# Four convolutions of a fused image kernel: four stages through DRAM, or one stream of row groups on 32x32 tiles of TensorE

## The edit

The four stages become one stream over 64 groups of eight rows (four pairs of rows). A partition is now (image, row of the pair, channel) or (pair, row of the pair, channel): 32 partitions hold one pair of rows of one image. Each matmul uses a 32 x 32 tile, and a convolution takes two of them per output pair and column tap. The convolutions 1 and 3 take partitions by image and leave them by pair ("across"), 2 and 4 go back ("along"). The blend, the hidden rows and the middle rows stay in SBUF in rings; DRAM is read for the two arrays of the blend and written for the output. The matmuls of convolutions 1, 2 and those of 3, 4 share one four-bank PSUM tile each. Every DMA touches 16 partitions. A group takes 4 x 96 matmuls, 24,576 in the program, which the profile would list as 49,152.

```diff
+PAIRS_A_GROUP = 4
+TAPS_X = 3
+def conv_chain(nc, src, mix_with, dst, weights, bias, edge):
     P = 128
+    Q = 32
     B, C, HP, W = src.shape
...
+    PAD = (HP - dst.shape[2]) // 2
+    G4 = PAIRS_A_GROUP
+    GROUPS = dst.shape[2] // (2 * G4)
+    LAST = GROUPS
+    RING = 4 * G4
+    LOADS = 16 * 2 * B
...
+        w_sb = sb("w", [P, 4, 2, TAPS_X, Q])
+        b_sb = sb("b", [P, 4])
+        e_sb = sb("e", [P, 6])
+        us = sb("us", [P, 4, G4, W])
+        xs = sb("xs", [P, 4, G4, W])
+        image = sb("image", [P, RING, W + 2])
+        hidden = sb("hidden", [P, 2, B, W + 2])
+        middle = sb("middle", [P, RING, W + 2])
+        deep = sb("deep", [P, 2, B, W + 2])
+        outs = sb("outs", [P, 2, G4, W])
+        ps = [ctx.enter_context(nc.psum_tensor(f"chain_ps{k}", [P, 4, W], F32)) for k in range(2)]
...
+        def every_cycle(eng, cycle):
+            for t in range(-1, 4):
+                cycle(t, t % 4)
+            with eng.Fori(4, LAST - 7, 4) as t:
+                for k in range(4):
+                    cycle(t + k, k)
+            for t in range(LAST - 4, LAST + 3):
+                cycle(t, t % 4)
+        def outs_of(m):
+            return range(1, G4) if first(m) else range(1) if final(m) else range(G4)
...
+            sp.dma_start(w_sb[:], weights).then_inc(w_in, 16)
+            sp.dma_start(b_sb[:, :], bias).then_inc(w_in, 16)
+            sp.dma_start(e_sb[:, :], edge).then_inc(w_in, 16)
+            def load(t, r):
+                if isinstance(t, int) and not 0 <= t < GROUPS:
+                    return
+                wait(sp, mix_done, t - 3)
+                for to, of in ((us, src), (xs, mix_with)):
+                    for b in range(B):
+                        for s in range(2):
+                            rows = of[b, :, bass.ds(t * (2 * G4) + (PAD + s), 2 * G4 - 1), :]
+                            sp.dma_start(to[Q * b + C * s:Q * b + C * s + C, r], rows[:, 0:2 * G4 - 1:2, :]).then_inc(loaded[r], 16)
+            for t in range(3):
+                load(t, t)
+            every_cycle(sp, lambda t, r: load(t + 4, r))
         @block.tensor
         def _(pe):
...
+            pe.wait_ge(w_in, 48)
+            pe.wait_ge(padded, 4)
+            def across(m, conv, to, ring, shift, made):
+                pe.sem_inc(taps_begun, 1)
+                for half in range(2):
+                    for dx in range(TAPS_X):
+                        for q in range(1 if final(m) else G4):
+                            if (first(m) and q == 0 and half == 0) or (final(m) and half == 1):
+                                continue
+                            lone = (first(m) and q == 0) or final(m)
+                            for b in range(B):
+                                mm = pe.matmul(to[Q * q:Q * q + Q, b, :], w_sb[Q * b:Q * b + Q, conv, half, dx, :],
+                                               ring[Q * b:Q * b + Q, (q + half - 1 + shift) % RING, dx:dx + W],
+                                               start=(dx == 0 and (half == 0 or lone)), stop=(dx == TAPS_X - 1 and (half == 1 or lone)))
+                mm.then_inc(made, 1)
+            def along(m, par, conv, to, rows, half, made):
+                pe.sem_inc(taps_begun, 1)
+                for dx in range(TAPS_X):
+                    for i in outs_of(m):
+                        q, p = (i, par) if half else ((i - 1) % G4, par if i else 1 - par)
+                        for b in range(B):
+                            mm = pe.matmul(to[Q * b:Q * b + Q, i, :], w_sb[Q * q:Q * q + Q, conv, half, dx, :],
+                                           rows[Q * q:Q * q + Q, p, b, dx:dx + W],
+                                           start=(half == 0 and dx == 0), stop=(half == 1 and dx == TAPS_X - 1))
+                mm.then_inc(made, 1)
+            def conv1(m, r):
+                if not there(m):
+                    return
+                pe.wait_ge(mix_done, GROUPS if final(m) else m + 1)
+                wait(pe, middle_done, m)
+                across(m, 0, ps[0], image, G4 * r, c1_made)
+            def conv2(m, r, half):
+                if not there(m):
+                    return
+                if half == 0:
+                    pe.wait_ge(hidden_done, m + 1)
+                    along(m, r % 2, 1, ps[0], hidden, 0, c2_begun)
                 else:
...
+                    pe.wait_ge(c2_begun, m + 1)
+                    along(m, r % 2, 1, ps[0], hidden, 1, c2_made)
+            def conv3(m, r):
+                if not there(m):
+                    return
+                pe.wait_ge(middle_done, LAST + 1 if final(m) else m + 2)
+                wait(pe, out_done, m)
+                across(m, 2, ps[1], middle, G4 * r + 1, c3_made)
+            def conv4(m, r, half):
+                if not there(m):
+                    return
+                if half == 0:
+                    pe.wait_ge(deep_done, m + 1)
+                    along(m, r % 2, 3, ps[1], deep, 0, c4_begun)
+                else:
+                    pe.wait_ge(c4_begun, m + 1)
+                    along(m, r % 2, 3, ps[1], deep, 1, c4_made)
+            def cycle(t, r):
+                conv2(t, r, 0)
+                conv3(t - 2, (r - 2) % 4)
+                conv2(t, r, 1)
+                conv4(t - 2, (r - 2) % 4, 0)
+                conv1(t + 1, (r + 1) % 4)
+                conv4(t - 2, (r - 2) % 4, 1)
+            every_cycle(pe, cycle)
+        @block.scalar
+        def _(act):
+            act.wait_ge(w_in, 48)
+            act.wait_ge(padded, 4)
+            def relu(m, par, conv, of, to):
...
+                return act.activation(to[:, par, :, 1:W + 1], of[:, :, :], ACT.Relu, bias=b_sb[:, conv:conv + 1])
+            def hide(m, r):
+                if not there(m):
+                    return
+                act.wait_ge(c1_made, m + 1)
+                relu(m, r % 2, 0, ps[0], hidden).then_inc(hidden_done, 1)
+            def deepen(m, r):
+                if not there(m):
+                    return
+                act.wait_ge(c3_made, m + 1)
+                relu(m, r % 2, 2, ps[1], deep).then_inc(deep_done, 1)
+            def store(m, r):
+                if not there(m):
+                    return
+                act.wait_ge(out_done, m + 1)
+                n, k = len(outs_of(m)), outs_of(m)[0]
+                for b in range(B):
+                    for s in range(2):
+                        rows = dst[b, :, bass.ds(m * (2 * G4) + (2 * k - 2 + s), 2 * n - 1), :]
+                        act.dma_start(rows[:, 0:2 * n - 1:2, :],
+                                      outs[Q * b + C * s:Q * b + C * s + C, r % 2, k:k + n]).then_inc(stored[r % 2], 16)
+            def cycle(t, r):
+                store(t - 3, (r - 3) % 4)
+                deepen(t - 2, (r - 2) % 4)
+                hide(t + 1, (r + 1) % 4)
+            every_cycle(act, cycle)
+            store(LAST, LAST % 4)
+            for k in range(2):
+                act.wait_ge(stored[k], LOADS * ((LAST - k) // 2 + 1))
         @block.vector
         def _(dve):
...
+            for a in (image, middle):
+                dve.memset(a[:, :, 0:W + 2:W + 1], 0.0).then_inc(padded, 1)
+            for a in (hidden, deep):
+                dve.memset(a[:, :, :, 0:W + 2:W + 1].rearrange("p k b w -> p (k b) w"), 0.0).then_inc(padded, 1)
+            dve.wait_ge(padded, 4)
+            dve.wait_ge(w_in, 48)
+            def mix(t, r):
+                if isinstance(t, int) and not 0 <= t < GROUPS:
+                    return
+                dve.wait_ge(loaded[r], (t + (4 - r)) * (LOADS // 2))
+                dve.tensor_scalar(xs[:, r], xs[:, r], 0.3, None, ALU.mult).then_inc(scaled, 1)
                 dve.wait_ge(scaled, t + 1)
...
+                wait(dve, c1_made, t - 2)
+                dve.scalar_tensor_tensor(out=image[:, G4 * r:G4 * r + G4, 1:W + 1], in0=us[:, r], scalar=0.7, in1=xs[:, r],
                                          op0=ALU.mult, op1=ALU.add).then_inc(mix_done, 1)
...
+            def add_image(m, r):
+                if not there(m):
+                    return
+                dve.wait_ge(c2_made, m + 1)
+                dve.wait_ge(mix_done, GROUPS if final(m) else m + 1)
+                lo, hi = outs_of(m)[0], outs_of(m)[-1] + 1
+                cuts = [lo, 1, hi] if r == 0 and lo == 0 and hi > 1 else [lo, hi]
+                for a, b in zip(cuts, cuts[1:]):
+                    s = (G4 * r + a - 1) % RING
+                    last = dve.scalar_tensor_tensor(out=middle[:, G4 * r + a:G4 * r + b, 1:W + 1], in0=ps[0][:, a:b, :],
+                                                    scalar=b_sb[:, 1:2], in1=image[:, s:s + b - a, 1:W + 1], op0=ALU.add, op1=ALU.add)
+                last.then_inc(middle_done, 1)
+            def add_middle(m, r):
+                if not there(m):
+                    return
+                dve.wait_ge(c4_made, m + 1)
+                dve.wait_ge(middle_done, m + 1)
```

(131 more changed lines are left out.)

## The program it belongs to

```python
y = 0.7 * flowed + 0.3 * attended        # end of the flow layer
def conv(x, w, b):                       # w is 16 x 16 x 3 x 3, zero padding of one pixel
    return conv_general_dilated(x, w, (1, 1), ((1, 1), (1, 1)), ("NCHW", "OIHW", "NCHW")) + b[None, :, None, None]
y = conv(relu(conv(y, w1, b1)), w2, b2) + y      # layer 2
y = conv(relu(conv(y, w3, b3)), w4, b4) + y      # layer 3
```

## Baseline

| what | value |
|---|---|
| timed executions | 31,193.23 us median (31,192.85; 31,193.23; 31,204.92) |
| span of the profiled execution | 31,173.6 us |
| convolution stages in it | from 27,543.1 us (first memset of L1198) to the end |
| TensorE busy (x matmuls), whole span | 29,340.7 us, 94% (x268,504) |
| TensorE, 30,300 to 31,100 us (fourth stage) | 800.00 of 800 us, granted clock 1.00 |
| DMA from 27,300 us on | 986.75 MB in 3,873.6 us, mean 255 GB/s; up to 391 GB/s in one slice of the first stage |
| issue of one DMA that touches 16 partitions (L163, attention stage) | 316 ns median on the queue |
| issue of one DMA of L1243 (96 partitions) | 574 to 578 ns median |

### Profiler output for the unedited kernel

The page is one execution under the profiler, slowest core; times in us unless marked ns, Lnnn a source line. Parts: engine busy times, 40 slices in busy tenths (PEclk is TensorE's granted clock), DMA queues, the critical chain, the costliest instruction groups (busy, mean ns, idle before and its releaser), DMA issues. The chain is left out here.

```text
span 31173.6 us, 711209 instructions
## 1 busy us (share of the span) xinstructions
PE 29340.7 (94%) x268504; PEld 13293.0 (43%) x268504; DVE 25145.9 (81%) x27502; ACT 24488.1 (79%) x26129; POOL 9619.1 (31%) x9868
## 2 busy tenths in 40 slices
PE   8999999999989989998998999999899999989999
PEld 5666666534434434433343333343334334433333
DVE  7877877799989989998998999899899889942102
ACT  7877877799989989998998998899899889930010
POOL 0000000044444434444443444444344444421000
PEclk9999999999999999999999999999999999999999
DMA  1111111399999999999999999999999999999667
GB/s 30 27 27 28 27 28 28 62 175 175 175 178 175 174 178 175 175 176 176 175 174 177 175 175 178 176 175 175 177 175 175 177 175 175 175 303 312 222 188 246
DMA packets 2325969, 4885.72 MB, mean 157 GB/s; under 512 B 632624, under 2 KB 764720, under 8 KB 2322608
## 3 DMA queue, kind: packets, MB, share of 16 engines
q0 software_dynamic: 1224320, 3655.97, 66.0%
q1 hardware_dynamic: 945328, 923.48, 11.1%
q10 hardware_dynamic: 154112, 270.62, 2.4%
HBM read 746.01 MB, written 497.03 MB: 40 GB/s over the span
## 5 line engine op out<-in xcount | busy, mean ns | idle before, releaser
L880 PE MATMUL surf_ps<-surf_u,surf_matf 64*64 64x512 f32 x184960 | 20226.8, 595 | 1180.9 <-ACT surf_Cc L929 771.9
L880 PEld LDWEIGHTS surf_ps<-surf_u,surf_matf 64*64 64x64 f32 x184960 | 8332.8, 134 | 13075.8 <-issue 13043.2
L986 POOL DMA_DIRECT2D surf_u<-surf_ds x4080 | 3476.4, 1162 | 3484.2 <-DVE surf_ds L1049 3021.4
L970 POOL DMA_DIRECT2D surf_p2q<-surf_p2q x1360 | 2006.4, 1475 | 6382.3 <-DVE surf_Hc L1065 6376.8
L1190 PE MATMUL conv_ps<-conv_rows,conv_w 128*96 128x512 f32 x8256 | 3555.4, 593 | 160.8 <-DVE conv_rows L1211 108.8
L964 POOL DMA_DIRECT2D surf_Hc<-surf_m x1360 | 1702.3, 1252 | 4504.9 <-DMA surf_Hc<-surf_Ha 3864.3
L1056 DVE SCALAR_TENSOR_TENSOR surf_rH<-surf_Hc,surf_dt_ab,surf_rH 128x1024 f32<-128x1024 f32 x1360 | 1746.3, 1284 | 1551.1 <-ACT surf_rH L912 1020.4
L937 ACT ACTIVATE surf_p2q<-surf_pq 128x2048 f32<-128x2048 f32 x1360 | 2588.7, 1903 | 85.4 <-DVE surf_pq L1021 80.4
L979 POOL DMA_DIRECT2D surf_nK<-surf_B x1360 | 1329.5, 978 | 3719.0 <-ACT surf_B L941 3525.4
L921 ACT ACTIVATE surf_rK<-surf_p2q 128x1024 f32<-128x1024 f32 x1360 | 1438.3, 1058 | 1317.8 <-DMA surf_p2q<-surf_p2q 1309.9
L1190 PEld LDWEIGHTS conv_ps<-conv_rows,conv_w 128*96 128x96 f32 x8256 | 1346.5, 163 | 2369.7 <-issue 2369.2
(11 more groups left out here) (92 smaller groups left out, 42468.2 us busy)
## 6 DMA issues: line engine op xcount, KB each, us to landing
surf_p2q<-surf_p2q POOLq DMA_DIRECT2D x1360, 512.0 KB, 10.7
surf_Hc<-surf_Ha POOLq DMA_DIRECT2D x1360, 512.0 KB, 12.4
surf_nK<-surf_B POOLq DMA_DIRECT2D x1360, 512.0 KB, 12.0
surf_Hc<-surf_m POOLq DMA_DIRECT2D x1360, 512.0 KB, 9.0
surf_u<-surf_ds POOLq DMA_DIRECT2D x1360, 256.0 KB, 6.6
surf_u<-surf_ds POOLq DMA_DIRECT2D x2720, 128.0 KB, 8.5
conv_rows<-hidden SPq DMA_DIRECT2D x688, 256.0 KB, 4.0
hidden<-conv_outs ACTq DMA_DIRECT2D x688, 192.0 KB, 4.6
```

The lines of the kernel that those rows point to most:

```text
L880: mm = pe.matmul(ps[out, t, :], matf[rows, mat, :], u[rows, k, t, off + 2:off + 2 + W], start=(i == 0), stop=(i == len(taps) - 1))
L970: pool.dma_start(buf("p2", par), buf("q2", par), accum_op=ALU.add).then_inc(g_sum, 16)
L986: pool.dma_start(u[rows, k, t, 2:W + 2].rearrange("p a w -> p (a w)"), ds[found, t, :], accum_op=ALU.add).then_inc(u_added, 16)
```

## A guess before measuring

TensorE was taken to bound the convolution stages, with 49,152 matmuls at 31 ns: 31,193 - 3,630 + 1,524 + 70 = 29,157, rounded to 29,150 us. The range was 28,930 to 30,300 us.

## On the chip

| | before | after |
|---|---|---|
| timed executions, median (lowest to highest) | 31,193.04 us (31,177.38 to 31,204.92) | 29,637.00 us (29,618.35 to 29,647.56) |
| span of the profiled execution | 31,173.6 us | 29,629.3 us (its own time 29,631.61 us) |
| convolution stages, first memset to the end | 27,543.1 to 31,173.6: 3,630.5 us | 27,580.9 to 29,629.3: 2,048.4 us |
| matmuls listed in them | 8,256 of 128 x 96 | 49,152 of 32 x 32 |
| bytes of instructions fetched, DMA queue q8, from 27,300 us (before) and in 2,000 us of the new stage (after) | 0.28 MB | 6.70 MB |

The ratio is 0.95, 95% interval 0.9487 to 0.9514. The convolutions take 1,582 us less. The new stage began 38 us later than the old ones had in these two executions.

A forecast was written before the change was run, and what follows sets the result against it.

The forecast's parts named there:

- sixteen tiles work at once: TensorE in the convolution stages: all sixteen 32 x 32 tiles overlap, 27 ns a matmul; 31 ns taken, 1,524 us for 49,152.
- eight tiles: Main rival, convolution stages: only eight tiles run at once, 54 ns a matmul, stage 2,650 us, kernel 30,280 us; chance about 0.15.
- four tiles at once: Slower rival, convolution stages: only four tiles run together, 109 ns a matmul, 5,358 us, end about 32,980 us; chance about 0.08.
- The figure of 31 ns: Instruction stream of TensorE: 64 matmuls with weight loads took 1.98 us, so it can nearly feed 27 ns; 31 ns taken.
- the overlap of four tiles: Earlier evidence: four column groups give (1.92 - 0.2) / 16 = 107 ns a matmul, against 109 ns in the 64 x 64 stage.
- What fits below TensorE: Per group, under TensorE's 23.8 us: VectorE 8.2, ScalarE 6.5, SyncE 5.1 us; waits mostly covered by half convolutions of 3.0 us.
- I add 70 us for filling, draining and the first loads: New convolution stage: 70 us added to the 1,524 us of matmuls for filling, draining and first loads.
- The DRAM traffic was taken to be free: New convolution stage: DRAM traffic falls to 201 MB, 132 GB/s, where up to 391 was reached; no time added.
- rounded down by 7: Final total of the kernel: the sum of 29,157 us was given as 29,150 us.

## Afterwards

### Why the prediction was right in direction and 487 us short in size

**Why the kernel got faster: this step held, and it is the main cause.** The kernel got faster because sixteen small tiles of TensorE work side by side. The convolution stages were bound by TensorE: 8,256 listed matmuls of 128 x 96, 431 ns each, 3,555 of 3,630 us. The change needs six times as many, but on 32 x 32 tiles, and the forecast was that sixteen tiles work at once, at 27 to 31 ns a matmul. Measured, 32 of them take 0.86 us at their closest, 27 ns each, and outside the pauses they start 31.7 ns apart on average: 1,556 us for all 49,152. With the same matmuls ordered so that one tile takes its three taps in a row, the stage took 14,139 us in place of 2,048, partly because the granted clock stayed at 0.50; an estimate for the full clock is half of that, 7,100 us. So the gain hangs on the round over all sixteen tiles, and not on the DRAM traffic that is saved: that kernel saves it too and is 10,500 us slower than before the change. The rivals, eight tiles (30,280 us) and four tiles at once (given as 32,980 us; the terms as written add up to 32,991), are out. The Trainium skill ("TensorE: Matmul & The Clock Gate", section "Measured speedup vs the span model") gives 10.6 times for one pack of 4 x 4 tiles. In this trace it is 431 / 31.7 = 13.6 times per listed matmul outside the pauses, and 431 / 41.7 = 10.3 times with them.

**The figure of 31 ns: right by luck.** The forecast read it from 64 matmuls of the attention stage with their weight loads, 1.98 us, as what the instruction stream can feed. (It left in the 0.2 us at the end of the burst that it took off from another burst when it worked out the overlap of four tiles; without them it is 28 ns.) But the stream can be issued faster: with matmuls of 256 columns in place of 512 they start 22.7 ns apart outside the pauses. The 31.7 ns are the array's 27 ns and some 5 ns more, since a stretch of 32 matmuls without a pause took 1.06 us in the median and 0.86 us only at its shortest. What these 5 ns are, some 230 us of the stage, stays open.

**What fits below TensorE: held.** ScalarE and VectorE were forecast to be covered, with Relus of 2.0 us and additions of 2.35 us. They took 1.97 and 2.35 us, and TensorE waited for Relus for 11.0 us in the whole stage.

**The step that failed: "I add 70 us for filling, draining and the first loads".** This term measured 492 us: 463 us of pauses (distances of more than 0.3 us from one matmul's start to the next), 22 us before the first matmul and 7 us after the last one started. The sum is 22 + 1,556 + 463 + 7 = 2,048 us, against 1,524 + 70 = 1,594 us as forecast. Of the miss of 487 us, this term is 422 us, and the 31.7 ns in place of 31 are 32 us. The other 33 us: the stages ahead took 26 us more (29,637 - 2,048 against 31,193 - 3,630), and I had rounded down by 7. The forecast gave nothing for the fetching of instructions. I had taken from a burst of 64 short matmuls that the stream can feed 31 ns a matmul, and burst and supply are not the same. The DRAM traffic was taken to be free because it is low on average, 132 GB/s; on average it was (102 GB/s), but it comes in bursts, and these hold up the instructions. The old convolutions fetched next to no instructions, 0.28 MB from 27,300 us on. The new ones fetch 6.70 MB in 2,000 us, since the loop over four cycles holds thousands of instructions. They come as 16 KB packets over the same DMA engines as the data, one for about 119 matmuls.

**What the pauses are: shown for most of them.** Of the 463 us, 280 us are pauses of more than 1 us, and 250 of these 280 us ended 1.1 to 1.9 us after a packet of instructions had landed. TensorE waited for Relus for only 11 us. With a quarter of the bytes in the loads, and everything else kept, the kernel took 29,370 us in place of 29,637, and the pauses fell from 463 to 150 us. With all bytes, but the 16 loads of a group issued in six portions over the cycle, it took 29,435 us, with 240 us of pauses. So the bursts of loads, 2 MB in some 15 us, hold up the packets of instructions: these landed 6.0 us apart (median) where loads filled most of the DMA engines' time, and 4.0 us where they hardly did. Spreading the loads brings back three quarters of what leaving most of their bytes out does. Of the rest, 3.2 to 3.8 us go at each jump back of the loop, every 106 us with the quarter loads. What makes up the other 183 us, pauses of 0.3 to 1 us, is not shown one by one; with the quarter loads they fell to 64 us. The Trainium skill ("Runtime: NRT & Kernel Launch", section "Instruction fetch mechanics") says that instructions are fetched in blocks of 16 KiB, 256 instructions, by the sequencer's own DMA queue, and that a taken branch to a page out of the window stalls until it is fetched; the trace agrees, with packets of 16,384 bytes and the 3.2 to 3.8 us at the jump. It also says that the cost of crossing from one block to the next is mostly hidden, and there the measurement decides: here some 250 of 2,048 us are pauses that ended just after a block had landed.

**How far below lies the next bound: just below.** With matmuls of 256 columns, the same number of them, the stage still took 1,928 us, and 1,672 us with the quarter loads as well; packets then came every 3.86 us (median), 32.7 ns a matmul. Less work per matmul buys little here, since the fetching has about the pace at which the matmuls start anyway.

### What to carry to other kernels

Small tiles of TensorE pay in full only if the stream goes round all of them and if instructions arrive as fast as matmuls start. Count how many matmuls one packet of instructions feeds (119 listed ones here, 16 KB), work out how long they take, compare with the distance of the packets on the instruction queue while little else moves (3.9 us here), and look for "issue" pauses in the middle of a run of matmuls. Where they follow bursts of DMA, spreading the issues over the cycle is a cheap remedy: 202 us here, with the same bytes.

### What was not expected of the hardware

- Bursts of loads delay the fetching of instructions: the packets came 4.50 us apart (median; 5% took over 7.5 us) with loads in one burst, and 4.12 us apart (5% over 5.5) with the same loads spread out. After a pause of more than 1 us TensorE started again 1.3 to 1.75 us after a landing (middle 80%).
- Only 5% of the packets landed closer than 3.2 to 3.4 us to the one before, whether the DMA engines were 30% or 56% busy. Single pairs landed 1.6 to 2.5 us apart, so this is a usual pace and not a limit.
- A kernel that kept TensorE listed as busy for 12,000 of 12,000 us, with a few of sixteen tiles at work, was granted 0.50 of the clock; the changed kernel, with all of them at work, 0.96. Both had entered the stage at 0.50, after TensorE had been idle for 115 us, and in the changed kernel it was 0.60 from 27,583 to 27,650 us and 0.80 in the 50 us after that.
